# A Mamba scan whose input products move to GpSimd, with rows of B spread by DMA and one decay buffer in PSUM

**Profiler page.** One profiled execution on the slowest core, in us unless ns is written; L12 is line 12 of the kernel. 1 busy time (PEld: TensorE's weight loads), 2 busy tenths in 40 slices (PEclk: granted clock), 3 DMA queues, 4 the chain that ended last, 5 costly groups with the idle time before them and its releaser, 6 DMA issues.

```text
span 5144.6 us, 78859 instructions
## 1 busy us (share of the span) xinstructions
PE 3804.3 (74%) x26314; PEld 2426.5 (47%) x26314; DVE 3237.1 (63%) x7543; ACT 2009.1 (39%) x3158; POOL 302.5 (6%) x802
## 2 busy tenths in 40 slices
PE   2868878766877797866687788877588688786655
PEld 1645545333664464533465545543257455453333
DVE  2534983886554587388555388567755559838834
ACT  1223445343333443534333344544334344453422
POOL 0000000100000000000101000000000000000000
PEclk6979999887887998888798899988789799888867
DMA  6020011112121002020221101111211200112021
GB/s 210 1 93 3 1 42 42 52 42 99 52 83 58 1 1 67 16 93 1 99 93 46 54 1 42 42 52 42 96 52 46 93 1 1 42 42 76 17 95 44
DMA packets 162758, 261.09 MB, mean 51 GB/s; under 512 B 10960, under 2 KB 119856, under 8 KB 161968
## 3 DMA queue, kind: packets, MB, share of 16 engines
q1 hardware_dynamic: 162352, 255.91, 14.6%
HBM read 164.73 MB, written 91.15 MB: 50 GB/s over the span
## 4 chain that ended last, share of the span: by engine, by line
issue 49%; PE 27%; DVE 11%; DMA 4%; ACT 4%; POOL 3%; SPq 2%; DVEq 0%; POOLq 0%; ACTq 0%
PE bank L1641 4%; PE bank L1652 3%; PE bank L1853 3%; POOL sb_rs L1409 2%; PE bank L984 2%; PE bank L963 2%; PE bank L911 1%; DVE sb_big L2040 1%; PE bank L942 1%; PE bank L966 1%; DMA sb_big<-key_parts 1%; DVE sb_small L1227 1%; DMA key_parts<-sb_big 1%; PE bank L488 1%; PE bank L543 1%
## 5 line engine op out<-in xcount | busy, mean ns | idle before, releaser
L1112 ACT ACTIVATE sb_big<-bank 77x512 f32<-77x512 f32 (+1 forms) x512 | 303.0, 593 | 489.0 <-PE bank L984 434.4
L963 PE MATMUL bank<-sb_big 128*77 128x128 bf16 (+1 forms) x2560 | 358.7, 231 | 165.7 <-issue 74.3
L1853 PE MATMUL bank<-sb_big,sb_weights_const 128*128 128x512 f32 x768 | 472.6, 718 | 0.0
L1924 ACT ACTIVATE sb_big<-sb_big,sb_Aneg 128x512 f32<-128x512 f32 x512 | 356.6, 715 | 296.4 <-DVE sb_big L2040 267.0
L2040 DVE TENSOR_TENSOR_SCAN sb_big<-sb_big 128x512 f32<-128x512 f32 x384 | 459.0, 1210 | 0.5 <-issue 0.5
L1835 PE MATMUL bank<-sb_big,sb_sel 96*128 96x512 bf16 x512 | 216.0, 429 | 327.4 <-DVE sb_big L2047 175.2
L1227 DVE TENSOR_REDUCE sb_small<-bank 128x4 f32<-128x308 f32 (+1 forms) x512 | 265.0, 523 | 305.9 <-PE bank L942 293.4
L963 PEld LDWEIGHTS bank<-sb_big 128*77 128x77 bf16 (+1 forms) x2560 | 269.8, 115 | 258.2 <-issue 201.8
L1409 POOL TENSOR_TENSOR sb_rs<-sb_ve,sb_weights_const 128x4 f32<-128x4 f32 x112 | 120.9, 1079 | 3137.0 <-DVE sb_ve L1395 3137.0
L966 PE MATMUL bank<-sb_topT,sb_pick 128*77 128x128 bf16 (+1 forms) x2048 | 300.5, 227 | 0.0
L1652 PE MATMUL bank<-sb_weights_L1f,sb_big 128*128 128x128 f32 x2048 | 282.3, 282 | 12.3 <-DVE sb_x L1721 11.7
(11 more groups left out here) (333 smaller groups left out, 7756.7 us busy)
## 6 DMA issues: line engine op xcount, KB each, us to landing
sb_big<-query_parts SPq DMA_DIRECT2D x160, 512.0 KB, 6.4
query_parts<-sb_big SPq DMA_DIRECT2D x120, 384.0 KB, 3.3
sb_big<-key_parts SPq DMA_DIRECT2D x64, 512.0 KB, 8.9
sb_big<-context_key_parts SPq DMA_DIRECT2D x64, 308.0 KB, 4.0
key_parts<-sb_big SPq DMA_DIRECT2D x48, 384.0 KB, 4.4
context_key_parts<-sb_big SPq DMA_DIRECT2D x48, 231.0 KB, 3.9
sb_big<-masked_key_parts SPq DMA_DIRECT2D x32, 308.0 KB, 3.8
masked_key_parts<-sb_big SPq DMA_DIRECT2D x24, 231.0 KB, 3.8
```

Of the source, the lines that this page charges most:

```text
L963: last = pe.matmul(dst, A.k(s)[0:A.rows, h, ck], A.q(s)[0:A.rows, h, cq], start=True, stop=A.linear)
L1112: act.activation(A.pT(s, u).rearrange("p a b -> p (a b)"), A.psum(s, ("shifted", u))[0:A.Tk, :], ACT.Exp, scale=A.scale).then_inc(*g.one(" ...
L1853: last = pe.matmul(m.bank[s][2 + half][:, :], m.const["ident"], M.h(s, 2 * (n % 2) + half), start=n == 0, stop=n == NS - 1)
L1924: act.activation(M.dA(s, half), M.dl(s, half), ACT.Exp, scale=m.Aneg[:, NS * half + n:NS * half + n + 1])\
```

**Old kernel.**

| | before |
|---|---|
| median of 3 runs | 5144.87 us |
| profiled execution, its own time | 5146.39 us |
| its span | 5144.6 us |
| granted TensorE clock, mean | 0.864 |
| TensorE busy | 3804.3 us (74%) |
| VectorE busy | 3237.1 us (63%) |
| ScalarE busy | 2009.1 us (39%) |
| GpSimd busy | 302.5 us (6%) |
| DMA | 261.09 MB; `sb_big<-query_parts` 512.0 KB a transfer, 6.4 us from issue to landing |

**Reference program.**

```python
def step(h, inp):
    d, b, c, ut = inp
    dA = jnp.exp(d[:, :, None] * A)
    h = dA * h + (d * ut)[:, :, None] * b[:, None, :]
    y = jnp.einsum('bdn,bn->bd', h, c)
    return (h, y)
...
dt, Bm, Cm = (dbc[..., :DTR], dbc[..., DTR:DTR + N], dbc[..., DTR + N:])
delta = jax.nn.softplus(dt @ dt_proj_w.T + dt_proj_b)
A = -jnp.exp(A_log)
y = _selective_scan(xi, delta, A, Bm, Cm, D)
y = y * jax.nn.silu(z)
return y @ out_proj_w.T
...
x_f = _mamba(xn, *margs)
x_r = jnp.flip(_mamba(jnp.flip(xn, 1), *margs), 1)
```

**Change tried.** B's rows are copied from PSUM to SBUF, written to DRAM, and read back two states at a time onto all 128 partitions (two buffers of a pair). Pool makes the inputs B times (delta u) from them. TensorE spreads only C. The decays go to bank 0 in PSUM, one half at a time in one buffer, and the halves are scanned one after the other: scan, product with C, scan, product with C.

```diff
-                "bc3": k_tiles(cat(bc, bc, bc)), "xdt": k_tiles(xp[:, :DTR]),
+                "bc4": k_tiles(cat(bc, bc, bc, bc)), "xdt": k_tiles(xp[:, :DTR]),
...
+    m.db = [nc.dram_tensor(f"state_rows{s}", [NS, N], F32, kind="Internal").ap() for s in range(STREAMS)]
...
-    def dA(self, s, half):
-        return cut(self.m.big[s], 5424 + 512 * half, N)
+    def dA(self, s):
+        return self.m.bank[s][0][:, :]
...
+    def rows(self, s):
+        return self.h(s, 2)[96:96 + NS]
+
+    def b_rows(self, s, pair):
+
+        return cut(self.m.big[s], 8192 + 1024 * (pair % 2), 2, N)
...
 PE
-        spread(0, 0)
-        spread(0, 1)
+        spread(0)
         for n in range(NS):
-            if n + 1 < NS:
-                yield M.scan_at(way, n, 0.5)
-                spread(n + 1, 0)
-                yield M.scan_at(way, n, 1.1)
-                spread(n + 1, 1)
             for half in range(2):
-                yield M.scan_at(way, n, 1.1 + 0.2 * half)
+                yield M.scan_at(way, n, 0.6 + 0.5 * half)
+                if half == 1 and n + 1 < NS:
+                    spread(n + 1)
...
 ACT
+        act.wait_ge(*g.at("mb_pe", ("bc", way)))
+        act.activation(M.rows(s), m.bank[s][0][96:96 + NS, :], ACT.Copy).then_inc(*g.one("mb_a", ("rows", way)))
...
-                yield M.at(way, 0.13) if n == 0 else M.scan_at(way, n - 1, 0.7 + 0.2 * half)
+                yield M.at(way, 0.13) if n + half == 0 else M.scan_at(way, n - 1 + half, 0.9 - 0.5 * half)
...
-                else:
-                    act.wait_ge(*g.at("sc_d", (way, n - 1, "scan", half)))
-                act.activation(M.dA(s, half), M.dl(s, half), ACT.Exp,
+                if half == 1:
+                    act.wait_ge(*g.at("sc_d", (way, n, "scan", 0)))
+                elif n >= 1:
+                    act.wait_ge(*g.at("sc_d", (way, n - 1, "scan", 1)))
+                act.activation(M.dA(s), M.dl(s, half), ACT.Exp,
...
 POOL
+    for way in range(2):
+        for n in range(NS):
+            for half in range(2):
+                yield M.at(way, 0.115) if n == 0 else M.scan_at(way, n - 1, 0.2 + 0.4 * half)
+                if n == 0:
+                    pool.wait_ge(*g.at("mb_d", ("du", way, half)))
+                if n % 2 == 0 and half == 0:
+                    pool.wait_ge(*g.landed("rb%d" % (n // 2 % 2), (way, n // 2)))
+                if n == 0 and half == 0:
+                    pool.wait_ge(*g.at("mb_d", ("abs", way, 1)))
+                if n >= 2:
+                    pool.wait_ge(*g.at("sc_y", (way, n - 2, half)))
+                pool.tensor_tensor(M.h(s, 2 * (n % 2) + half), M.b_rows(s, n // 2)[:, n % 2, :], M.du(s, half), ALU.mult)\
+                    .then_inc(*g.one("sc_in", (way, n, half)))
+
+
+def mamba_sp(sp, g, m, M):
+    s = g.s
+    for way in range(2):
+        yield M.at(way, 0.05)
+        sp.wait_ge(*g.at("mb_a", ("rows", way)))
+        sp.dma_start(m.db[s], M.rows(s)).then_inc(*g.landing("wb", way))
+        for pair in range(NS // 2):
+            if pair == 0:
+                yield M.at(way, 0.08)
+                sp.wait_ge(*g.landed("wb", way))
+            elif pair >= 2:
+                yield M.scan_at(way, 2 * pair - 3, 0.1)
+                sp.wait_ge(*g.at("sc_in", (way, 2 * pair - 3, 1)))
+            sp.dma_start(M.b_rows(s, pair), m.db[s][None, 2 * pair:2 * pair + 2, :].to_broadcast([128, 2, N]))\
+              .then_inc(*g.landing("rb%d" % (pair % 2), (way, pair)))
...
 DVE
         for n in range(NS):
             for half in range(2):
-                yield M.scan_at(way, n, 0.15 * half)
-                dve.wait_ge(*g.at("sc_bc", (way, n, 0)))
-                if n >= 2:
-                    dve.wait_ge(*g.at("sc_y", (way, n - 2, half)))
+                yield M.scan_at(way, n, 0.1 + 0.5 * half)
+                dve.wait_ge(*g.at("sc_da", (way, n, half)))
+                dve.wait_ge(*g.at("sc_in", (way, n, half)))
                 h = M.h(s, 2 * (n % 2) + half)
-                dve.tensor_tensor(h, m.bank[s][0][:, :], M.du(s, half), ALU.mult)\
-                   .then_inc(*g.one("sc_d", (way, n, "in", half)))
-            for half in range(2):
-                yield M.scan_at(way, n, 0.33 + 0.17 * half)
-                dve.wait_ge(*g.at("sc_da", (way, n, half)))
-                dve.wait_ge(*g.at("sc_d", (way, n, "in", half)))
-                h = M.h(s, 2 * (n % 2) + half)
-                dve.tensor_tensor_scan(h, M.dA(s, half), h, 0.0, ALU.mult, ALU.add)\
+                dve.tensor_tensor_scan(h, M.dA(s), h, 0.0, ALU.mult, ALU.add)\
                    .then_inc(*g.one("sc_d", (way, n, "scan", half)))
-            for half in range(2):
-                yield M.scan_at(way, n, 0.67 + 0.16 * half)
-                dve.wait_ge(*g.at("sc_bc", (way, n, 1)))
+                yield M.scan_at(way, n, 0.35 + 0.5 * half)
+                dve.wait_ge(*g.at("sc_bc", (way, n)))
                 dve.wait_ge(*g.at("sc_d", (way, n, "scan", half)))
-                h = M.h(s, 2 * (n % 2) + half)
                 dve.tensor_tensor(h, m.bank[s][1][:, :], h, ALU.mult)\
                    .then_inc(*g.one("sc_d", (way, n, "out", half)))
```

More of the change, by code:

```diff
@@ L217 @@
     mb_pe="PE: Mamba", mb_a="ACT: Mamba", mb_d="DVE: Mamba", mb_p="Pool: Mamba",
-    sc_bc="PE: a row of B or C on all partitions", sc_da="ACT: decay", sc_d="DVE: scan", sc_y="PE: state added to y",
+    sc_bc="PE: a row of C on all partitions", sc_da="ACT: decay", sc_d="DVE: scan", sc_y="PE: state added to y",
+    sc_in="Pool: a state's input",
     qf_pe="PE: quantised network", qf_a="ACT: quantised network", qf_d="DVE: quantised network",
@@ L224 @@
 LANDINGS = dict(
+    wb="rows of B are in DRAM", rb0="an even pair of rows of B is on all partitions",
+    rb1="an odd pair of rows of B is on all partitions",
     wq="query parts are in DRAM", wk="key parts are in DRAM", wm="the masked keys' row is in DRAM",
@@ L1769, in rest @@
     def rest(self, s):
-        return self.dA(s, 0)[0:96]
+        return cut(self.m.big[s], 5424, N)[0:96]
+    def rows(self, s):
+        return self.h(s, 2)[96:96 + NS]
+    def b_rows(self, s, pair):
+        return cut(self.m.big[s], 8192 + 1024 * (pair % 2), 2, N)
     def mid(self, s):
@@ L1809, in mamba_pe @@
         for half in range(2):
-            last = pe.matmul(m.bank[s][0][0:96, :], M.w("bc3", 96 * half, 96 * half + 96), M.u(s, half),
+            last = pe.matmul(m.bank[s][0][:, :], M.w("bc4", 128 * half, 128 * half + 128), M.u(s, half),
                              start=half == 0, stop=half == 1)
@@ L1827, in mamba_pe, with spread @@
             free[s, 2 + half] = ("mb_d", ("abs", way, half))
-        def spread(n, k):
-            row = n + NS * k
+        def spread(n):
+            row = n + NS
             if n == 0:
                 pe.wait_ge(*g.at("mb_d", ("parts", way)))
[L1834 to L1837, removed]
+            g.wait_free(pe, free, s, 1)
+            pe.matmul(m.bank[s][1][:, :], m.sel3[0:96, row:row + 1].to_broadcast([96, 128]), M.parts(s),
+                      start=True, stop=True).then_inc(*g.one("sc_bc", (way, n)))
+            free[s, 1] = ("sc_d", (way, n, "out", 1))
         yield M.at(way, 0.13)
-        spread(0, 0)
-        spread(0, 1)
+        spread(0)
         for n in range(NS):
-            if n + 1 < NS:
-                yield M.scan_at(way, n, 0.5)
-                spread(n + 1, 0)
-                yield M.scan_at(way, n, 1.1)
-                spread(n + 1, 1)
             for half in range(2):
-                yield M.scan_at(way, n, 1.1 + 0.2 * half)
+                yield M.scan_at(way, n, 0.6 + 0.5 * half)
+                if half == 1 and n + 1 < NS:
+                    spread(n + 1)
                 pe.wait_ge(*g.at("sc_d", (way, n, "out", half)))
@@ L1857, in mamba_pe @@
         yield M.at(way, 0.98)
+        free[s, 0] = ("sc_d", (way, NS - 1, "scan", 1))
         g.wait_free(pe, free, s, 0)
@@ L2051, in mamba_dve @@
             dve.wait_ge(*g.at("sc_y", (way, NS - 1, half)))
-            dve.wait_ge(*g.at("sc_d", (way, NS - 1, "in", half)))
+            dve.wait_ge(*g.at("sc_in", (way, NS - 1, half)))
             dve.scalar_tensor_tensor(out=M.timed(M.du(s, half), way),
@@ L2620, in sublayer @@
                     yield from heads_sp(sp, g, m, S[key])
+                if key == "L2a":
+                    yield from mamba_sp(sp, g, m, M)
                 if key == "L0a" and number + 1 < PASSES:
```

**Predicted.** VectorE, fullest during Mamba, was taken as the bound: 348 us off less 170 given back leaves near 180, of which some is lost to TensorE as next limit, so 135 us gained, 5010 us; range 4890 to 5130.

**Effect.** The edit saved 1.4% of the run time.

The changed kernel takes 5071.61 us (median of 4 runs, 5064.36 to 5079.59) against 5145.6 us of before in the same comparison (4 runs): a ratio of 0.9856, 95% interval 0.9841 to 0.9872, 74 us less. The forecast was 135 us less.

A forecast was written before the change was run, and what follows sets the result against it.

The forecast's parts named there:

- The step that takes 348 us off VectorE: Mamba's scan loops: the input products leave VectorE, 512 at 0.68 us, 348 us over the kernel.
- this limit: Mamba stretches: TensorE, busy 199 of 240 us, takes over as limit; gain falls from near 180 to 135 us.
- The step on TensorE's spreads, 110 us: Mamba on TensorE: 256 spreading matmuls at 0.43 us go, 110 us over the kernel.
- The step that charges the single decay buffer with 170 us: Mamba scans: 0.15 us each, 75 us, as much again for ScalarE's other work, 20 us for PSUM reads.
- 0.05 us of a hand-over: Between ScalarE's exponential and VectorE's scan: two hand-overs of 0.05 us, within an estimated 0.15 us per scan.
- 0.04 us for a scan that reads PSUM: VectorE's scans: reading PSUM may cost 0.04 us more each, 20 us in all.
- GpSimd's product: Pool takes 512 products at 1.28 to 2.11 us, 2.6 to 4.2 us per state against some 7.5, running ahead.
- the strongest way to slower: Scans wait 0.85 us instead of 0.3: 435 us against 348, plus slower scans, about 5230 us; slower 0.16.
- scans slower beside Pool: Addition to the slower case: VectorE's scans lengthen beside Pool's work; no size of its own given.
- The late decays and products: Slower case: ScalarE and Pool, in program order with the other stream's work, deliver late; scans wait 0.85 us.

**Why the prediction was right in direction and in range, and where its sum was wrong.**

The forecast was 5010 us, faster; the kernel takes 5071.6 us, 0.9856 of before (0.9841 to 0.9872).

**Main cause of the outcome.** VectorE's relief was counted as time of the kernel, and little of it is. Taking the input products off VectorE and half of the spreading matmuls off TensorE is worth 84 us when nothing replaces them: the kernel before without both took 5058.6 us against 5142.5, though VectorE's busy time fell by 294. (This probe and the next leave B out of the state: the scan reads delta u itself.) In the changed kernel two things of similar size lie on top and nearly cancel. Its new form of the decays (one buffer in PSUM, halves one after another) goes with 36 us less: 5022.7 us without products, against 5058.6 with the old form. Doing the products on GpSimd, with the loads of B, costs 49 us: 5071.6 against 5022.7. -84 - 36 + 49 is -71; the 74 measured differ by the 3 us between two medians of the kernel before.

**The step that takes 348 us off VectorE.** It was mis-sized first as an occupancy. VectorE's instructions overlap: independent ones start 0.60 us apart though each lasts 0.68, as here before the change:

```profile
602.15 0.68 DVE L2033 TENSOR_TENSOR sb_big<-bank,sb_big 128x512 f32<-128x512 f32 x1
602.75 0.68 DVE L684 COPY sb_big<-bank 128x512 f32<-128x512 f32 x1
```

Leaving the 512 out took 294 us from VectorE's busy time. Then that was taken for time of the kernel, and it is not: the span fell by 91 us, and 203 us became idle time of VectorE. VectorE was busy 0.89 of the stretch of stream 0 and 0.77 of stream 1's, but between its instructions it and TensorE wait for each other over two streams in a fixed order; with the products gone VectorE waited 117 us longer for TensorE's results of the other stream's attention in two of its lines. The prediction knew of this limit ("some is lost where TensorE, busy 199 of 240 us, takes over as the limit") and gave it 45 us; it is over 200. In the changed kernel only 205 of the 294 us are off VectorE's busy time: the new form of the decays puts 42 back (2985.1 against 2943.0 us), in part because a product with C right behind its own scan starts 1.26 us after the scan's start and another instruction 1.13 (medians), and the products on GpSimd put 47 back.

**The step on TensorE's spreads, 110 us.** It was named and not put in the sum. Its size was that of durations which overlap: put back on TensorE in the changed kernel (each row of C spread twice), 256 spreads made TensorE busy 59 us longer and the kernel 40 us slower, 5111.2 against 5071.6. More than half of the measured gain goes with them. A relief of TensorE by 288 us more (states added in one bf16 pass) gave 69 us. Neither engine alone is the limit: of TensorE's time a quarter (69 of 288) to two thirds (40 of 59) counts, of VectorE's less. As an estimate, if 40 of the 84 us belong to the spreads, 44 are left for VectorE's 294.

**The step that charges the single decay buffer with 170 us.** No row stood behind its 0.05 us of a hand-over and its 0.04 us for a scan that reads PSUM. The waits came out well in size (105.5 us for decays in the trace, against 75 to 150), and the scan from PSUM costs 0.002 to 0.007 us more. But a wait is not yet a loss. VectorE waits the same 105.1 us in the kernel without products that is 36 us faster than the one with two buffers, so whatever the waits cost, the rest of the new form gives more. In the scan loops, to the end of TensorE's last addition, 25 of these 36 us lie. They lie at the loops' ends: from the first scan to the last one the sixteen loops are even 14 us longer, 11 of which are one product with C more in each, and from the last scan to the last addition 38 us shorter, 4.1 us a loop against 6.4. The order by halves lets TensorE add the first half while VectorE still works on the second. That is read from the two traces; order, place and single buffer were not tried one by one without the products.

**The term that was missing: GpSimd beside VectorE.** The prediction priced GpSimd's product by its own duration and found room for it, rightly (1.30 us, VectorE waited 7.2 us in all for products). It left out what the product does to VectorE's instructions that run at the same time. The same 7031 instructions of VectorE are busy 3032.4 us with the products and 2985.1 without, 47 us, close to the price of 49; the scan loops are 48 us longer, VectorE is busy 48 us more in them and idle as long as without. What got longer are the other stream's instructions from SBUF to SBUF: the normalisation's tensor_scalar takes 399 ns instead of 342 on average, the quantised network's scalar_tensor_tensor 911 instead of 748. Instructions that read PSUM are not slower. That this makes the 49 us is argued from these equal sums, not shown by a run of its own: GpSimd's share of the chain that ended last also rose, from 3% to 7%, and the loads of B's rows were not tried alone (they land in 3.8 us and no scan waited for them).

**Why the decays go to PSUM with it.** With the one decay buffer in SBUF the kernel took 5125.2 us, 54 more, the scan's mean went from 1217 to 1346 ns and its longest from 1226 to 2376. With two buffers in SBUF and the old order it took 5239.9 us, slower than before the change (1.019), scans of 1482 ns. So part of the strongest way to slower that the prediction told ("scans slower beside Pool") is real, and the second half of the change avoids it for the scans; the prediction gave it no price, as 435 - 348 alone makes its 5230 us. The late decays and products that it put in the first place did not come: 0.21 us of waiting for decays per scan, against its 0.85. The Trainium skill has the rule, in "SBUF — State Buffer", section "Who interferes with whom": a VectorE instruction with two SBUF inputs contends with a GpSimd instruction that reads SBUF, and so can a tensor_scalar in a 2-port mode. The traces agree for a scan and a scalar_tensor_tensor with both inputs in SBUF, and for tensor_scalar in f32 from SBUF to SBUF, whose durations sum up to 313.5 us with the products and 281.2 without; which mode it ran in no trace shows.

The forecast of 135 us came near because two large errors offset each other: a gain taken at 348 us, of which a quarter was there, and a loss of 170 us that was not. The missing term (49 us) and the new form's own gain (36 us) nearly cancelled too. The direction was reasoned; that the number came out at less than double of the 74 us is luck.

**What to carry to other kernels.**

Before work moves from VectorE to GpSimd, list VectorE's instructions that will run beside it, of every stream, and see where they read. One operand in PSUM kept a scan at 1.217 us where two in SBUF made it 1.35 to 1.48 us. But counting inputs is not enough: tensor_scalar, with a single tensor in SBUF beside its scalars, was hit too, and made 32 of the some 51 us that VectorE's durations grew by, while the normalisation's statistics, also with one SBUF input, were not. An engine that is 0.8 to 0.9 busy in a stretch is not worth its relief one to one when two streams alternate in a fixed order: leave the work out once and see what is left, here 84 us of 294. A wait on the relieved engine is not a loss of its own length: here 105 us of waits stood in a form that was 36 us faster. And when two orders are compared by stretches, let the stretches end at the same piece of work: from scan to scan a pass seemed to gain 5 us in its loops, to the last addition it gains 15.

**What the runs showed of the hardware.**

- A scan of VectorE (128x512 f32) with both operands in SBUF and a product of GpSimd with both in SBUF do not slow each other evenly; in the moment shown one stands until the other has ended: 2.18 us for a scan that began 0.2 us after a product, 2376 ns and 2298 ns as the longest of each, medians 1223 and 1291.
- Short instructions with one tensor in SBUF are hit in the same way: a tensor_scalar on 128x4 f32 went from 0.17 to 1.27 us beside a product of 1.28 us. Beside the same products the statistics of the normalisation (128x128 f32 from SBUF) stayed at 281 ns against 280, and instructions that read PSUM stayed as they were.
- Reading the decay from PSUM and writing it there costs neither engine: scans 1214 ns against 1212, exponentials 691 ns against 714 (medians).
- Durations of neighbours overlap, so durations times count is not occupancy: 256 more spreads of 0.44 us on average made TensorE busy 59 us longer, and 512 products of 0.68 us left out took 294 us off VectorE.
